# A macaron block (FFN, RWKV attention, FFN) on 8 cores: the chain from the first FFN to the scan rebuilt

## The diff under test

- The values are taken as `W_v2 * x_now + W_v1 * x_before`, with `W_v1 = W_v * tm_v` and `W_v2 = W_v - W_v1`, both made on GpSimd (`v_last`, `v_this`). Before, they were `W_v * x_now + (W_v * tm_v) * xx`.
- The statistics of OWN are aggregated before those of PRE are begun.
- ScalarE copies both halves of the transposed PRE into `ha`, which VectorE did.
- Three of four parts of the spreading matrices are made in steps 9 to 11 of the FFN, in a buffer of their own.
- The exp table is loaded, and `decays()` runs, at the FFN's last step; the scaling of `decay_t` moves from VectorE to GpSimd. A further exp table load stands ahead of `token_powers()`.
- `keep_clock` before the transposes has 9 products where it had 11.

```diff
-        spread = turned_sb[:]. ...
+        spread_sb = sb("spread_sb", [P, 3 * D // 4, P], F32R)
...
@@ GpSimd
-            for s in range(LATE[0] + 1, STEPS_1):
+            for s in range(LATE[0] + 1, STEPS_1 - 1):
                 scale(s)
             pool.wait_ge(c_loaded, 16)
             nc.gpsimd.tensor_scalar(lam[:], par("time_decay"), DECAY_MAX, None, ALU.min).then_inc(decay_cut, 1)
+            scale(STEPS_1 - 1)
...
             pool.wait_ge(aw_loaded, 16)
-            pool.wait_ge(inter_done, STEPS_1)
+            wait_all_split(pool)
+            w_v = aw[:, MIX.index("v")]
             for k in range(K):
-                nc.gpsimd.tensor_scalar(v_mixed[:, k, :], aw[:, MIX.index("v"), k, :], par("tm_v", k), None,
+                nc.gpsimd.tensor_scalar(v_last[:, k, :], w_v[:, k, :], par("tm_v", k), None,
                                         ALU.mult).then_inc(v_mixed_done, 1)
-            wait_all_split(pool)
+            pool.wait_ge(v_mixed_done, K)
+            nc.gpsimd.tensor_tensor(v_this, w_v, v_last, ALU.subtract).then_inc(v_mixed_done, 1)
+            pool.wait_ge(decay_done, 1)
+            for k in range(K):
+                part = decay_t[:, k::K, :]
+                nc.gpsimd.tensor_scalar(part, part, decay[:, k:k + 1], None, ALU.mult).then_inc(dt_done, 1)
...
@@ ScalarE
             for s in range(6, STEPS_1):
                 silu(s)
                 it_high(s - 1)
                 for i in pieces_in(s):
                     piece_high(i)
+                if SPREAD_AT <= s < SPREAD_AT + 3:
+                    spread_matrices(s - SPREAD_AT)
+            load_table(1, ACT.Exp)
             it_high(STEPS_1 - 1)
+            decays()
             load_table(2, ACT.Sqrt)
-            spread_matrices(0)
-            spread_matrices(1)
             norm_root(N_A0)
             norm_root(N_A1)
-            spread_matrices(2)
+            spread_matrices(3)
             wait_all_split(act)
             act.wait_ge(h_turned, 3)
             nc.scalar.copy(ha[:, :, P + 1:SEQ + 1], by_k(half(T[0], 0))).then_inc(ha_done, 1)
-            spread_matrices(3)
-            load_table(1, ACT.Exp)
-            decays()
+            act.wait_ge(h_turned, 4)
+            nc.scalar.copy(ha[:, :, 1:P + 1], by_k(half(T[1], 0))).then_inc(ha_pre, 1)
+            nc.scalar.copy(ha[:, :, 0:1], by_k(half(T[1], 0))[:, :, 1:2]).then_inc(ha_first, 1)
...
             nc.scalar.copy(r_t[:], by_k(half(T[1], 0))).then_inc(r_out, 1)
+            load_table(6, ACT.Exp)
             token_powers()
...
@@ VectorE
             for t in (OWN, PRE):
-                nc.vector.bn_stats(stats[:, t, :], x[:, t, :]).then_inc(ln_stats, 1)
-            for t in (OWN, PRE):
-                norm_mean(N_A0 + t)
+                norm_stats(N_A0 + t, x[:, t, :])
...
-            dve.wait_ge(h_turned, 4)
-            nc.vector.tensor_copy(ha[:, :, 1:P + 1], by_k(half(T[1], 0))).then_inc(ha_pre, 1)
-            nc.vector.tensor_copy(ha[:, :, 0:1], by_k(half(T[1], 0))[:, :, 1:2]).then_inc(ha_pre, 1)
...
-            for k in range(K):
-                part = decay_t[:, k::K, :]
-                nc.vector.tensor_scalar(part, part, decay[:, k:k + 1], None, ALU.mult).then_inc(dt_done, 1)
@@ TensorE, own_values_project
+                pe.wait_ge(v_mixed_done, K + 1)
                 for c in range(K):
                     cols = slice(c * P, (c + 1) * P)
                     for kk in range(K):
-                        nc.tensor.matmul(by_k(half(bank, 0))[:, c, :], aw[:, MIX.index("v"), kk, cols],
-                                         ha[:, kk, P + 1:SEQ + 1], start=(kk == 0), stop=False)
-                    if c == 0:
-                        pe.wait_ge(v_mixed_done, K)
-                        pe.wait_ge(xx_done, 1)
+                        nc.tensor.matmul(by_k(half(bank, 0))[:, c, :], v_this[:, kk, cols],
+                                         ha[:, kk, P + 1:SEQ + 1], start=(c == 0 and kk == 0), stop=False)
+                pe.wait_ge(ha_pre, 1)
+                for c in range(K):
+                    cols = slice(c * P, (c + 1) * P)
                     for kk in range(K):
-                        mm = nc.tensor.matmul(by_k(half(bank, 0))[:, c, :], v_mixed[:, kk, cols],
-                                              xx[:, kk, P:SEQ], start=False, stop=(kk == K - 1))
+                        mm = nc.tensor.matmul(by_k(half(bank, 0))[:, c, :], v_last[:, kk, cols],
+                                              ha[:, kk, P:SEQ], start=False, stop=(c == K - 1 and kk == K - 1))
                 mm.then_inc(done, 1)
```

More of the change, by code:

```diff
@@ L60 @@
 SR, NR, TR = 2, 3, 2
+SPREAD_AT = 9
 LATE = (2,)
@@ L72 @@
 BIG = 3.0e38
-TABLE_LOADS = 6
-WARM_START, WARM_H, WARM_NORM, WARM_MIX, WARM_OUT, WARM_H2 = 9, 3, 11, 1, 14, 3
+TABLE_LOADS = 7
+WARM_START, WARM_H, WARM_NORM, WARM_MIX, WARM_OUT, WARM_H2 = 9, 3, 9, 1, 14, 3
 N_F0, N_F1, N_A0, N_A1, N_O, N_F2 = range(6)
@@ L200, in macaron, with spread @@
         it_hi, it_lo = turned_sb[:, 0], turned_sb[:, 1]
-        spread = turned_sb[:].rearrange("p a r w -> p (a r w)").rearrange("p (j m) -> p j m", j=D)
+        spread_sb = sb("spread_sb", [P, 3 * D // 4, P], F32R)
+        spread_parts = [spread_sb[:, i * D // 4:(i + 1) * D // 4] for i in range(3)]
+        spread_parts.append(turned_sb[:, 0, 0, :].rearrange("p (j m) -> p j m", m=P))
+        def spread(j):
+            part, at = divmod(j, D // 4)
+            return spread_parts[part][:, at, :]
         eps = sb("eps", [P, 1])
@@ L236, in macaron @@
         k_pre, v_pre = h[:, 0], h[:, 1]
-        v_mixed = sil[:, 0, :].rearrange("p (k c) -> p k c", k=K)
+        v_last, v_this = (part.rearrange("p u t -> p (u t)").rearrange("p (k c) -> p k c", k=K) for part in products)
         rw, own = xm["r"], xm["k"][:, :, P:SEQ]
@@ L294, in macaron @@
         ffn_added = sem("ffn_added")
-        (ha_done, ha_pre, xx_done, xx_pre_done, xm_done, xm_pre_done, xm_g_done, pre_scaled, g_scaled, ru_done,
+        (ha_done, ha_pre, ha_first, xx_done, xx_pre_done, xm_done, xm_pre_done, xm_g_done, pre_scaled, g_scaled, ru_done,
          x_biased) = (
-            sem(n) for n in ("ha_done", "ha_pre", "xx_done", "xx_pre_done", "xm_done", "xm_pre_done", "xm_g_done",
+            sem(n) for n in ("ha_done", "ha_pre", "ha_first", "xx_done", "xx_pre_done", "xm_done", "xm_pre_done", "xm_g_done",
                             "pre_scaled", "g_scaled", "ru_done", "x_biased"))
@@ L403, in _ @@
             pool.wait_ge(aw_loaded, 16)
-            pool.wait_ge(inter_done, STEPS_1)
+            wait_all_split(pool)
+            w_v = aw[:, MIX.index("v")]
             for k in range(K):
-                nc.gpsimd.tensor_scalar(v_mixed[:, k, :], aw[:, MIX.index("v"), k, :], par("tm_v", k), None,
+                nc.gpsimd.tensor_scalar(v_last[:, k, :], w_v[:, k, :], par("tm_v", k), None,
                                         ALU.mult).then_inc(v_mixed_done, 1)
-            wait_all_split(pool)
+            pool.wait_ge(v_mixed_done, K)
[4 more added lines that the diff above has]
+                nc.gpsimd.tensor_scalar(part, part, decay[:, k:k + 1], None, ALU.mult).then_inc(dt_done, 1)
             nc.gpsimd.memset(ks[:, :, 0:1], 0.0).then_inc(pads_set, 1)
-            pool.wait_ge(ha_pre, 2)
+            pool.wait_ge(ha_pre, 1)
+            pool.wait_ge(ha_first, 1)
             nc.gpsimd.tensor_tensor(xx[:, :, 0:P], ha[:, :, 0:P], ha[:, :, 1:P + 1],
@@ L577, in _, with spread_matrices @@
             piece_high(10)
+            def spread_matrices(part):
+                if part == 3:
+                    act.wait_ge(down_done, STEPS_1)
+                js = slice(part * D // 4, (part + 1) * D // 4)
+                nc.scalar.copy(spread_parts[part].rearrange("p j (i h) -> p j i h", h=HEADS),
+                               ident.rearrange("p (j h) -> p j h", h=HEADS)[:, js].unsqueeze(2).broadcast_to(
+                                   [P, D // 4, D, HEADS])).then_inc(spread_done, 1)
             for s in range(6, STEPS_1):
@@ L917, in _ @@
             for m in "kr":
-                first = P if m in "vk" else 0
+                first = P if m == "k" else 0
                 for k in range(K):
@@ L976, in _ @@
             dve.wait_ge(pads_set, 3)
-            dve.wait_ge(decay_done, 1)
-            dve.wait_ge(dt_set, 2)
-            dve.wait_ge(h_turned, 4)
-            for k in range(K):
-                part = decay_t[:, k::K, :]
-                nc.vector.tensor_scalar(part, part, decay[:, k:k + 1], None, ALU.mult).then_inc(dt_done, 1)
             v_low()
@@ L1181, in spread_v @@
                     out = half(VB[b % len(VB)], u)
-                    nc.tensor.matmul(out, spread[:, b * UB + u, :], v_hi[:, :, 0:P], start=True, stop=False)
-                    mm = nc.tensor.matmul(out, spread[:, b * UB + u, :], v_lo[:, :, 0:P], start=False, stop=True)
+                    nc.tensor.matmul(out, spread(b * UB + u), v_hi[:, :, 0:P], start=True, stop=False)
```

(1 more changed line is left out.)

## What the kernel has to compute

```python
x = x + 0.5 * ffn(layernorm(x))
x = x + attn(layernorm(x))
x = x + 0.5 * ffn(layernorm(x))          # x: (4, 256, 256)

# attn, C = 256 channels, 16 heads of 16
xx = concat([x[:, 1:2], x[:, :-1]], 1) - x            # the token before, minus this one
k, v, r = (x + xx*tm_k) @ Wk.T, (x + xx*tm_v) @ Wv.T, (x + xx*tm_r) @ Wr.T
g = sigmoid((x + xx*tm_g) @ Wg.T)
w = exp(-exp(time_decay))
for t in tokens:                                      # per head
    kv = k_t[:, None] * v_t[None, :]
    o_t = r_t @ (S + time_first[:, None] * kv);  S = w[:, None] * S + kv
y = (o * g) @ Wo.T;  return layernorm(y) * ln_w + ln_b

# ffn: 16 routed experts (top 6 of 16, weights comb) of width 176, and a shared one of 352
out = sum_e comb[:, e] * ((silu(h @ gate_e.T) * (h @ up_e.T)) @ down_e.T) + shared(h)
```

## The kernel as it stood

| | before |
|---|---|
| median of 3 runs | 130.77 us (130.43 to 131.19) |
| profiled execution: its time | 130.62 us |
| profiled execution: span, slowest of 8 cores | 128.8 us (127.8 to 128.8) |
| granted TensorE clock, all cores | 1.0 of full speed |
| PE busy | 118.9 us (92%) |
| VectorE (DVE) busy | 83.2 us (65%) |
| ScalarE (ACT) busy | 61.6 us (48%) |
| GpSimd (POOL) busy | 41.8 us (32%) |

### Its profile

One profiled execution on the slowest core, in us unless ns is written; L12 is line 12 of the kernel. 1 busy time (PEld: TensorE's weight loads), 2 busy tenths in 40 slices (PEclk: granted clock), 3 DMA queues, 4 the chain that ended last, 5 costly groups with the idle time before them and its releaser, 6 DMA issues.

```text
span 128.8 us, 2338 instructions; the slowest of 8 cores (127.8 to 128.8 us)
## 1 busy us (share of the span) xinstructions
PE 118.9 (92%) x860; PEld 110.1 (85%) x860; DVE 83.2 (65%) x169; ACT 61.6 (48%) x115; POOL 41.8 (32%) x50
## 2 busy tenths in 40 slices
PE   5969996999999999998998999997889999999991
PEld 5949996999899999998896899875689888998991
DVE  0686899669796677757367699996364664440441
ACT  3559157595743963354498769500017313131320
POOL 4010000472515443243732268878000042133100
PEclk9999999999999999999999999999999999999999
DMA  4899972774788327991000000000000000000001
GB/s 98 192 281 287 301 279 66 189 235 164 183 266 262 107 41 234 271 313 45 5 0 0 0 0 0 5 3 0 0 3 0 5 0 0 0 0 0 5 0 41
DMA packets 4187, 12.50 MB, mean 97 GB/s; under 512 B 592, under 2 KB 1232, under 8 KB 4048
## 3 DMA queue, kind: packets, MB, share of 16 engines
q1 hardware_dynamic: 3888, 12.19, 32.1%
q10 hardware_dynamic: 288, 0.16, 0.4%
HBM read 12.22 MB, written 0.13 MB: 96 GB/s over the span
## 4 chain that ended last, share of the span: by engine, by line
PE 37%; POOL 18%; issue 18%; DVE 13%; ACT 6%; DMA 5%; SPq 0%; POOLq 0%; DVEq 0%; ACTq 0%
POOL sil L392 12%; PE G L1090 5%; DMA raw<-in_w 5%; PE U L1090 5%; PE Y L1033 4%; POOL raw L428 4%; PE Y L1035 4%; PE Y L1034 4%; DVE w_lo L712 3%; PE G L1094 2%; PE U L1094 2%; PE T L1106 2%; POOL sil L428 2%; PE G L1142 2%; PE Y L1196 2%
## 5 line engine op out<-in xcount | busy, mean ns | idle before, releaser
L392 POOL TENSOR_TENSOR sil<-sil,cb 128x512 f32<-128x512 f32 (+1 forms) x11 | 16.9, 1538 | 38.0 <-ACT sil L510 22.0
L712 DVE TENSOR_TENSOR w_lo<-raw,w_hi 128x1024 fp32r<-128x1024 f32 (+2 forms) x21 | 22.9, 1104 | 1.4 <-ACT w_hi L503 1.4
L1033 PE MATMUL Y<-w_hi,turned_sb 128*128 128x256 f32 x75 | 21.9, 292 | 2.0 <-DVE w_lo L712 1.6
L510 ACT ACTIVATE sil<-G 128x512 f32<-128x512 f32 (+2 forms) x21 | 11.6, 554 | 23.6 <-PE G L1035 14.3
L1034 PE MATMUL Y<-w_hi,turned_sb 128*128 128x256 f32 x75 | 21.0, 279 | 0.0
L1035 PE MATMUL Y<-w_lo,turned_sb 128*128 128x256 f32 x75 | 21.0, 279 | 0.0
L503 ACT CAST w_hi<-raw 128x1024 fp32r<-128x1024 f32 (+2 forms) x20 | 19.0, 972 | 1.1 <-DMA raw<-in_w 1.0
L523 ACT CAST turned_sb<-T 128x512 fp32r<-128x512 f32 (+2 forms) x21 | 11.3, 539 | 16.0 <-PE T L1106 8.9
L1033 PEld LDWEIGHTS Y<-w_hi,turned_sb 128*128 128x128 f32 x75 | 14.2, 189 | 3.0 <-DVE turned_sb L758 2.1
L732 DVE TENSOR_TENSOR T<-sil,U 128x512 f32<-128x512 f32 (+1 forms) x14 | 8.9, 638 | 10.2 <-POOL sil L392 10.1
L758 DVE TENSOR_TENSOR turned_sb<-T,turned_sb 128x512 fp32r<-128x512 f32 (+2 forms) x21 | 13.2, 630 | 3.2 <-ACT turned_sb L523 3.2
(11 more groups left out here) (176 smaller groups left out, 261.6 us busy)
## 6 DMA issues: line engine op xcount, KB each, us to landing
raw<-in_w SPq DMA_DIRECT2D x15, 512.0 KB, 5.4
aw<-in_aw SPq DMA_DIRECT2D x1, 1280.0 KB, 10.7
raw<-in_w SPq DMA_DIRECT2D x3, 384.0 KB, 6.6
raw<-in_w SPq DMA_DIRECT2D x3, 256.0 KB, 3.7
cst<-in_consts SPq DMA_DIRECT2D x1, 514.5 KB, 6.7
x<-in_x ACTq DMA_DIRECT2D x1, 128.0 KB, 3.2
x<-in_x SPq DMA_DIRECT2D x1, 128.0 KB, 3.0
power_t<-in_decay_rows SPq DMA_DIRECT2D x1, 128.0 KB, 7.0
```

Source lines behind the costliest of these rows:

```text
L392: nc.gpsimd.tensor_tensor(by, by, weight, ALU.mult).then_inc(scaled_done, 1)
L510: nc.scalar.activation(sil[:, s % SR, 0:n], G[s % 2][:, 0:n], ACT.Silu).then_inc(sil_done, 1)
L712: nc.vector.tensor_tensor(piece(w_lo, i), raw[:, i % RAW, 0:n], piece(w_hi, i).bitcast(F32), ALU.subtract).then_inc(lo_done, 1)
L1033: nc.tensor.matmul(out, m_h, w_h, start=first, stop=False)
```

## Measured

Run time stayed within half a per cent, down by 0.33%.

The kernel after took 130.51 us (median of 22 runs, 130.08 to 130.84), the kernel before beside it 130.93 us (22 runs). The ratio is 0.9967, 95% interval [0.9957, 0.9978]: 0.42 us less. Ratios and averages leave out two executions of the kernel before (142.07 and 141.99 us), in which the cores of one die showed a lower granted clock.

The account below looks back on a forecast made before the run. One chain to the first outer product was taken to bind; entry 0.5 us earlier, against batch 4 about 0.2 late, was called a net gain of 0.3 to 0.5 us from 130.77, predicting 130.3 us, range 129.5 to 131.1.

Parts of the forecast that it names:

- one chain: Last down products through value projection to first outer product: one binding chain; VectorE nearly gapless after, only earlier start counts.
- The projection: Value projection ahead of the scan: sixteen gapless passes in 2.12 us, not 2.70, bringing v forward about 0.58 us.
- Statistics of OWN first: Behind the FFN, taking the statistics of OWN first gives perhaps 0.1 us.
- ScalarE's hold on the split of v: Before the split of v, the scaling of the prefix's keys still on ScalarE may hold back 0.2 us.
- What freed ScalarE: ScalarE no longer runs the 1.28 us table load ahead of the split of v; spreading matrices move into FFN idle time.
- Entry to the scan: Start of the scan, at the first outer product: 0.5 us earlier.
- The decay scaling: Moved to GpSimd, it should be through just before the difference comes; no separate size given.
- The added table load: Exp load behind the copy of r delays the gate input's scaling to about 77.1; batch 4 reaches VectorE about 0.2 late.
- The way to the other side: FFN's last split delayed, GpSimd's queue holding prefix's difference, late gate input stalling TensorE: 1.2 against 0.5, 131.45 us, chance 0.12.
- The sum: Whole kernel: net gain 0.3 to 0.5 us, 130.77 to 130.35; predicted 130.3 us.

## Looking back

### Why the prediction was right in its sum, and which terms were off

**The main cause.** The kernel became 0.42 us faster (130.93 to 130.51 us, ratio 0.9967 [0.9957, 0.9978]) because the stretch from the first statistics behind the FFN to the first scan shrank from 8.33 to 7.57 us (mean of 8 cores), of which 0.29 was given back before the attention's product with the gate. The stretch needed two things together. The value projection no longer waits for the difference to the token before (2.70 to 2.02 us): with its old form put back, the stretch was 8.19 us. And the engines behind it are free when it ends: with the new projection alone on the old kernel the stretch was 8.32 us and the time that of the kernel before (ratio 0.9990 [0.9968, 1.0012]), since ScalarE came to the split of v 0.82 us after v was ready. With only the scaling of the decay tile put back on VectorE it was 8.16 us.

**What bounds the kernel there.** The prediction said that one chain leads to the first outer product, that VectorE is nearly gapless behind it, and that only an earlier entry counts. From the entry on this holds: from the first scan to the product with the gate, 16.67 us stay 16.67 when the entry moves by 0.76 us and nothing else disturbs, as the run with the gate's input ahead of the added table load shows (7.57 and 16.67). Up to the entry it was not one chain. Before the change, v was ready at 71.59 us and ScalarE, busy without a gap, came to its split at 71.69 (core 5), so two chains ended within 0.1 us of each other:

```profile
68.64 0.62 ACT L591 CAST turned_sb<-ident 128x512 fp32r<-128x512 f32 x1
...
71.69 0.36 ACT L618 CAST v_hi<-U 128x256 fp32r<-128x256 f32 x1
```

**The projection.** It was to lose about 0.58 us; it lost 0.68. Sixteen passes took 2.02 us against the 2.12 worked out by doubling eight.

**Statistics of OWN first.** It was put at 0.1. The normalisation of OWN began 0.19 us earlier after the first statistics (1.47 to 1.28), and the projection 0.15 earlier on core 5 (2.97 to 2.82). In the kernel after, GpSimd scales the decay tile beside the normalisation, which takes 0.48 to 0.52 us on the eight cores, and the projection begins 2.82 to 2.87 us after the first statistics. With these scalings alone back on VectorE, the normalisation takes 0.41 and the projection begins at 2.76 to 2.77. So their place on GpSimd costs 0.05 to 0.1 us here.

**ScalarE's hold on the split of v.** It was feared that the prefix's scaling holds the split back 0.2. The split began 0.09 us after v was ready, and it began 0.10 after it in the run with the old form of the projection, where ScalarE stood idle. So the hold cost nothing.

**What freed ScalarE.** The prediction named the 1.28 us exp table load that no longer stands ahead of the split, and gave the spreading matrices no value. The load counted for less. With the exp load, the decays and the prefix's copies where they had been, but the spreading matrices still made early, the split came 5.08 us after the first statistics: 0.14 later than in the kernel after (4.94), against 0.84 later in the kernel before (5.78). One cast of the spreading matrices, 0.62 us (at 68.64 above), had stood in that queue. So with the spreading matrices early, the early exp load gave ScalarE 0.14 us, and its price was the added load, which gave back 0.29. Whether the early load alone would have freed ScalarE no run shows: none put the spreading matrices back alone.

**Entry to the scan.** This is the step that was mis-sized: 0.5 us predicted, 0.76 measured. The projection's gain and that of the statistics were put too low, by 0.10 and 0.05, and the allowance of 0.2 for ScalarE was not needed. Against these stand 0.08 us lost between the upper and the lower part of v (0.40 to 0.47 us on core 5), for which no run shows the reason.

**The decay scaling.** The prediction saw only that GpSimd would be through in time, which it was (ended at 68.91, its next work began at 69.75). It gave the departure from VectorE no value. It was needed: put back alone, the scalings stood between the mixes of k and r and the lower part of v, took 1.09 us instead of 0.62, and cost 0.59 us. About 0.47 of it is the longer duration. In the kernel before they cost little, because the split came so late that they fitted in front of it.

**The added table load.** The mechanism was as foretold: it delays the gate's input, GpSimd's addition, the gate's projection and the spreading of batch 4. Counted from the first statistics on core 5, the scaling of the gate's input was to start 1.0 us later than before (1.5 less the 0.5 gained) and started 0.74 later, which is 1.5 less the 0.76 gained. The gate's projection was to start 0.13 earlier than before (78.0 against 78.13) and started 0.41 earlier. The give-back was put at 0.2 us and measured 0.29, and moving the load behind the gate's input brought all of it back (16.96 to 16.67 us). The load takes 1.28 us in the trace, with a dummy instruction of 0.20 behind it. The Trainium skill, "ScalarE: Activation LUTs", section "What ACT_TABLE_LOAD costs", measures about 1283 ns for the load; by that number, the trace agrees.

**The way to the other side.** It had the exp load delaying the FFN's last split. It did not: from the start of the last silu to the start of that split it is 2.15 us on core 5 in both kernels (61.41 to 63.56 before, 61.87 to 64.02 after), as that load fits into idle time. Nor did GpSimd's queue hold back the prefix's difference. The third part of it, the late gate input, did come: TensorE waited 0.18 us for it, which is part of the give-back.

**The sum.** The two terms, 0.5 gained and 0.2 given back, make 0.3, so 130.47 us; the prediction called the net 0.3 to 0.5 and gave 130.3 us, 0.47 below the 130.77 us it started from. Measured were 0.76 gained and 0.29 given back, 0.47 by these two stretches and 0.42 by the times. That the total came so near is luck in part. Both of its terms were too small, the entry by 0.26 and the give-back by 0.09, and these errors partly cancel; the departure of the scalings from VectorE, which the gain needed, had no term; and the time given lies at the far end of the net gain, not at the sum of the terms.

### What to carry to other kernels

When a chain passes through several in-order engines that are nearly equally late, shortening one step pays nothing by itself: list for each engine when it would reach the next link, and count the gain only up to the second latest. Give work that is taken off such an engine a price as well: here two scalings that looked like side work decided over 0.59 of the 0.76 us. Before adding a table load to an in-order engine, look at what stands behind it in that queue; here 1.28 us of load cost nothing behind the gate's input and 0.29 us ahead of it. Where spans of one run scatter by a microsecond, compare stages between two fixed instructions on every core: here they agreed within 0.06 us and showed 0.29 us that the times of the slowest core did not resolve. Count each time from such an instruction of its own core, too: 0.45 us of shift between two traces is as large as the gain.

### What was not expected of the hardware

Two 128x256 scalings on VectorE (one SBUF tensor times a column) took 0.62 us with GpSimd idle for nearly all of it (347 to 354 ns each), and 1.08 to 1.09 us on every core when a GpSimd addition of 0.73 to 0.78 us ran across them. Only one of the pair grew, and which one depended on when the addition began. With only the scalings put back on VectorE, the addition began 0.04 to 0.05 us before the first scaling, and the first took 826 to 831 ns and the second 341 to 342. With the late exp load put back as well, it began 0.14 to 0.15 us into the first, and the first took 341 to 345 ns and the second 816 to 821. In both runs, on all 8 cores, the long one ended 0.14 to 0.16 us after the addition did. The Trainium skill, "SBUF — State Buffer", section "Who interferes with whom", says that VectorE in a 2-port perf mode and GpSimd contend for one port pair, and that whoever issues first holds it while the other fully blocks. The durations agree with that; that the scalings ran in such a mode is not shown, and no run here took away the GpSimd addition alone, so the cause is a reading and not shown.

In the run with only the scalings put back, the added 0.39 us stall of VectorE in the attention's layernorm, with the semaphore events naming no other engine, stays open.
